# Layer 0's attention norms in a decoder kernel: variance from ScalarE's squares instead of VectorE's batch statistics

**Profiler page.** How to read it: one execution, slowest core, us unless ns; L and a number is a source line. 1 busy time by engine, 2 the same in 40 slices (tenths; PEclk the granted TensorE clock), 3 DMA queues, 4 the chain that set the end, 5 groups by cost and what they waited for, 6 DMA issues and landing times. The chain is left out here.

```text
span 1297.4 us, 34332 instructions; the slowest of 8 cores (1273.4 to 1297.4 us)
## 1 busy us (share of the span) xinstructions
PE 1071.7 (83%) x14970; PEld 677.4 (52%) x14970; DVE 989.5 (76%) x1465; ACT 655.7 (51%) x964; POOL 381.7 (29%) x301
## 2 busy tenths in 40 slices
PE   5789999988999889993899999976628997956577
PEld 3456666655666666662444444434415665624464
DVE  3998888846788788875776479989973696979764
ACT  2555555565565566542222279879932553423221
POOL 1465555532324433442000022214620011114420
PEclk9898888888889899876799999996758997977589
DMA  6111111130122211101210033262428368411100
GB/s 150 50 51 50 51 50 34 49 101 19 48 74 67 74 58 44 37 19 50 58 41 9 1 106 96 93 185 97 154 58 240 101 200 224 136 27 53 53 11 17
DMA packets 55441, 98.50 MB, mean 76 GB/s; under 512 B 14492, under 2 KB 17660, under 8 KB 53916
## 3 DMA queue, kind: packets, MB, share of 16 engines
q1 hardware_dynamic: 55292, 96.31, 25.3%
HBM read 75.58 MB, written 20.71 MB: 74 GB/s over the span
## 5 line engine op out<-in xcount | busy, mean ns | idle before, releaser
L1836 PE MATMUL f0g_ps_w<-f0x_xqT,f0u_wgu 128*128 128x512 f16 (+1 forms) x1056 | 233.3, 381 | 6.1 <-ACT f0g_up L1898 4.7
L1836 PEld LDWEIGHTS f0g_ps_w<-f0x_xqT,f0u_wgu 128*128 128x128 f16 (+1 forms) x1056 | 105.6, 101 | 129.1 <-ACT f0g_up L1898 7.7
L1457 POOL TENSOR_TENSOR a_pr<-a_pr,a_cross_rs 128x1024 f32<-128x1024 f32 x32 | 60.5, 1910 | 152.2 <-DVE a_cross_rs L1322 152.2
L2115 POOL TENSOR_SCALAR f_inner<-f0g_gate_count,f0g_gate_par 128x512 f32<-128x512 uint16 (+1 forms) x44 | 33.7, 767 | 216.0 <-ACT f0g_gate_count L1888 216.0
L1154 ACT ACTIVATE a_pr<-a_sc 128x1024 f32<-128x1024 f32 x32 | 33.8, 1058 | 108.2 <-DVE a_sc L1312 108.0
L941 PEld LDWEIGHTS a_ps_s<-a_kp,a_full 32*64 32x64 f32 x4096 | 73.6, 148 | 26.4 <-issue 26.2
L941 PE MATMUL a_ps_s<-a_kp,a_full 32*64 32x32 f32 x4096 | 78.6, 231 | 8.6 <-issue 8.6
L825 PE MATMUL a_ps_qkv<-a_w_all,f0w_wd 128*128 128x256 f16 (+1 forms) x384 | 79.6, 368 | 7.1 <-DVE f0w_wd L57 7.1
L1308 DVE TENSOR_REDUCE a_cross_mx<-a_ps_s 128x32 f32<-128x1024 f32 x32 | 39.1, 1222 | 45.7 <-PE a_ps_s L941 45.6
L1877 ACT ACTIVATE f_inner<-f0g_ps_w 128x512 f32<-128x512 f32 (+1 forms) x44 | 26.2, 597 | 90.9 <-PE f0g_ps_w L1836 90.9
L2001 DVE TENSOR_REDUCE f0g_gate_ends<-f_inner 128x1 f32<-128x512 f32 (+1 forms) x44 | 30.1, 684 | 46.0 <-ACT f_inner L1877 45.8
(11 more groups left out here) (338 smaller groups left out, 2688.1 us busy)
## 6 DMA issues: line engine op xcount, KB each, us to landing
up_scratch<-f0g_up SPq DMA_DIRECT2D x40, 256.0 KB, 2.8
f0x_xqT<-up_scratch SPq DMA_DIRECT2D x10, 1024.0 KB, 4.8
x_after<-a_xn SPq DMA_DIRECT2D x32, 256.0 KB, 2.2
h_stage<-in_latent_q SPq DMA_DIRECT2D x8, 1024.0 KB, 9.0
h_stage<-in_latent_o SPq DMA_DIRECT2D x8, 1024.0 KB, 8.5
a_xt<-in_x SPq DMA_DIRECT2D x16, 256.0 KB, 3.5
a_xt<-x_after SPq DMA_DIRECT2D x16, 256.0 KB, 2.8
f0u_xg<-x_after SPq DMA_DIRECT2D x16, 256.0 KB, 2.9
```

The source lines that it names most:

```text
L1457: nc.gpsimd.tensor_tensor(part, part, cross.per_row(cross.rs, g).unsqueeze(2).broadcast_to([P, 2 * cross.SLOTS, cross.SPAN]), ALU.mult).th ...
L1836: mm = pe.matmul(ps_w[0:r, bank, :], wgu[:, a, m, c, it * P:it * P + r], xqT[:, g, b, c, :], start=(c, a, b) == products[0], stop=(c, a, b ...
```

**Old kernel.**

| | us |
|---|---|
| median of 3 runs | 1298.52 (1293.37 to 1374.95) |
| span of the profiled execution, slowest core (core 4) | 1297.4 |
| spans of the 8 cores | 1273.4 to 1297.4 |

**Task.**

```python
def _layernorm(x, axis=-1, eps=1e-05):
    m = jnp.mean(x, axis=axis, keepdims=True)
    v = jnp.var(x, axis=axis, keepdims=True)
    return (x - m) / jnp.sqrt(v + eps)

x = _layernorm(x + _L0_attn_ref(x, ...))             # 32 heads of 16, sequences of 64
x = _layernorm(x + _L0_xattn_ref(x, ctx_4096, ...))  # 8 heads of 8, windows of 16

# in _L0_ffn_ref, for each of the three weights, blocks of 32:
scale = jnp.maximum(jnp.max(jnp.abs(wb), axis=-1, keepdims=True) / qmax, 1e-12)   # qmax = 7
wq = jnp.clip(jnp.round(wb / scale), -qmax - 1, qmax) * scale
```

**Modification.** In the norms of layer 0's two attentions the residual also sums its output (`accum_out`). POOL makes the negative mean of the sum, ACT squares `y` minus the mean with a sum of its own, and POOL makes variance plus epsilon, the power and the shift of it. DVE's three statistics instructions go. ACT's squares stand first in the turn of the first stage, ahead of `keep_probs`; in the second stage they stand between `keep_k` and `keep_v`. POOL's part stands at the head of the turn, ahead of `rotated`; before, it stood at the end of the turn ahead of it, so that its neighbours in POOL's order stay the same. The rounding of a weight piece is one DVE pass instead of two: the clip to -8 and 7 is left out (the scale is the block's largest magnitude over 7).

```diff
@@ Norm
+    def mean(self, pool, turn):
+        pool.wait_ge(self.y_ready, turn + self.ahead)
+        self.nc.gpsimd.tensor_scalar(self.minus_mean[:, :], self.total[:, :], -1.0 / D, 0.0, ALU.mult, ALU.add).then_inc(self.mean_ready, 1)
+
+    def squared_on_scalar(self, act, turn):
+        act.wait_ge(self.mean_ready, turn)
+        self.wait_for_copy(act, turn)
+        self.nc.scalar.activation(self.xn(turn), self.y[:, :], ACT.Square, bias=self.minus_mean[:, :], accum_out=self.squares[:, :]
+                                  ).then_inc(self.squared, 1)
+
+    def root_and_shift_of_squares(self, pool, turn, m_half):
+        pool.wait_ge(self.squared, turn)
+        self.nc.gpsimd.tensor_scalar(self.ve[:, :], self.squares[:, :], 1.0 / D, EPS, ALU.mult, ALU.add).then_inc(self.ve_ready, 1)
+        self.root(pool, turn, m_half)
+        pool.wait_ge(self.rstd_ready, turn)
+        self.nc.gpsimd.tensor_tensor(self.shift[:, :], self.minus_mean[:, :], self.rstd[:, :], ALU.mult).then_inc(self.shift_ready, 1)
@@ rounded_steps (STEPS = 5 instead of 6)
-        self.nc.vector.tensor_scalar(flat, flat, MAGIC, MAGIC + 7.0, ALU.add, ALU.min).then_inc(self.step, 1)
-        dve.wait_ge(self.step, n * self.STEPS + 5)
-        self.nc.vector.tensor_scalar(flat, flat, MAGIC - 8.0, MAGIC, ALU.max, ALU.subtract).then_inc(self.step, 1)
+        self.nc.vector.tensor_scalar(flat, flat, MAGIC, MAGIC, ALU.add, ALU.subtract).then_inc(self.step, 1)
@@ ACT, first stage
                 for t in TURNS[:-1]:
+                    if real(t - 2):
+                        norm.squared_on_scalar(act, t - 2)
                     if real(t - 1):
                         keep_probs(t - 1)
                     if real(t - 2):
@@ ACT, second stage
                     if cross.real(t + 2):
                         keep_k(t + 2)
+                    if cross.real(t - 2):
+                        if t - 2 > 2:
+                            act.wait_ge(cross.ends_ready, t - 4)
+                        norm.squared_on_scalar(act, NT + t - 2)
                     if cross.real(t):
                         keep_v(t)
@@ DVE, both stages: residual(...) and cross_residual(...) with accum_out=norm.total[:, :], and
-                        norm.moments(dve, t - 1)
...
-                        norm.moments(dve, NT + t - 2)
...
@@ POOL, first stage
                 for t in TURNS[:-1]:
+                    if real(t - 2):
+                        norm.mean(pool, t - 2)
+                        norm.root_and_shift_of_squares(pool, t - 2, m_half)
                     if real(t + 2):
                         rotated(t + 2)
...
-                    if real(t - 1):
-                        norm.root_and_shift(pool, t - 1, m_half)
@@ POOL, second stage
                     if cross.real(t - 2):
-                        norm.root_and_shift(pool, NT + t - 2, m_half)
+                        norm.mean(pool, NT + t - 2)
+                        norm.root_and_shift_of_squares(pool, NT + t - 2, m_half)
```

More of the change, by code:

```diff
@@ L110, in __init__ @@
         self.shift = s.sb("shift", [P, 1])
+        self.total = s.sb("total", [P, 1])
+        self.minus_mean = s.sb("minus_mean", [P, 1])
+        self.squares = s.sb("squares", [P, 1])
+        self.mean_ready = s.sem("mean_ready")
+        self.squared = s.sem("squared")
         self.shift_ready = s.sem("shift_ready")
@@ L237 @@
     BLK = 32
-    STEPS = 6
+    STEPS = 5
     NAME = "blocks"
@@ L1216, in _ @@
                         blocks.high(act, split_piece(t))
+                norm.squared_on_scalar(act, NT - 1)
                 keep_probs(NT)
@@ L1222, in _ @@
                 cross_exps(1, 1)
+                norm.squared_on_scalar(act, NT)
                 for t in cross.TURNS[2:]:
@@ L1241, in _ @@
                     if cross.real(t - 2):
-                        if t - 2 > 2:
-                            act.wait_ge(cross.ends_ready, t - 4)
                         norm.normed_on_scalar(act, NT + t - 2)
@@ L1302, in residual @@
                     nc.vector.scalar_tensor_tensor(norm.y[:, :], bank("y", turn).rearrange("p c n -> p (c n)"), SPLIT ** -2,
-                                                   xt[:, turn % XR, :], ALU.mult, ALU.add).then_inc(norm.y_ready, 1)
+                                                   xt[:, turn % XR, :], ALU.mult, ALU.add, accum_out=norm.total[:, :]).then_inc(norm.y_ready, 1)
                 def cross_softmax_a(turn, g):
@@ L1336, in cross_residual @@
                     dve.wait_ge(norm.xn_ready, NT + turn - 1)
-                    nc.vector.scalar_tensor_tensor(norm.y[:, :], cross.bank("y", turn), cross.bias[:, 3:4], xt[:, (NT + turn) % XR, :], ALU.add, ALU.add
-                                                   ).then_inc(norm.y_ready, 1)
+                    nc.vector.scalar_tensor_tensor(norm.y[:, :], cross.bank("y", turn), cross.bias[:, 3:4], xt[:, (NT + turn) % XR, :], ALU.add, ALU.add,
+                                                   accum_out=norm.total[:, :]).then_inc(norm.y_ready, 1)
                 def ends(turn):
@@ L1400, in _ @@
                 residual(NT)
-                norm.moments(dve, NT)
                 cross_softmax_b(1)
@@ L1423, in _ @@
                         own_heads(t - 1, 1)
-                norm.end(dve, 2 * NT)
                 dve.wait_ge(cross.ends_ready, NT)
@@ L1469, in _ @@
                         blocks.low(pool, split_piece(t - 1))
-                    if real(t - 1):
-                        norm.root_and_shift(pool, t - 1, m_half)
-                norm.root_and_shift(pool, NT, m_half)
+                norm.mean(pool, NT - 1)
+                norm.root_and_shift_of_squares(pool, NT - 1, m_half)
+                norm.mean(pool, NT)
+                norm.root_and_shift_of_squares(pool, NT, m_half)
                 cross_normalised(1)
```

**Estimate beforehand.** The prediction took TensorE (PE), not VectorE, to hold both attention stages. It added 10 us for the first stage and took off 4 us for the second from 1298.5 us: about 1304 us, range 1288 to 1320.

**Outcome.** The kernel now needs 1.5% more time.

The changed kernel took 1318.67 us (median of 5, 1312.76 to 1324.78) against 1298.52 us. The ratio is 1.0147, 95% interval 1.0094 to 1.0201: about 19 us slower by the ratio. Some executions of every kernel are slower at a lower clock; the ratios leave them out and the medians don't, so that the two don't divide exactly. The profiled execution's span is 1314.6 us on its slowest core; the mean of the eight spans rose from 1287.8 to 1305.7 us.

What follows compares the result with a forecast made beforehand.

Steps and rivals of the forecast that it cites:

- the sum of +6 us: Whole kernel: +10 us in the first stage and -4 us in the second, on 1298.5 us, about 1304 us.
- a saving that the sum put at next to nothing: VectorE, both stages: 0.69 us statistics and about 0.5 us more saved per turn, 0.69 us rounding per piece, mostly worth nothing.
- squares in front of the copy waiting for POOL behind a low half: First stage: ScalarE's squares, ahead of its copy of the turned probabilities, wait for POOL's mean behind a low half; +10 us.
- The other turns: First-stage turns in which POOL computes no low half: POOL is idle there, and they cost nothing.
- 1.2 to 1.5 us in each of about seven turns, +10 us in all: First stage: attend matmuls begin about 1.2 us later, later copies and scores 1.5; about 7 such turns, +10 us.
- What VectorE saves is mostly worth nothing: Both attention stages: PE, busy 366.84 of 400 us, holds them, not VectorE (321.95), so VectorE's savings bring little.
- Second stage, -4 us: Squares find the mean ready, push ScalarE by 0.85 us; VectorE comes 2 us earlier; PE's wait, at most 5.1 us, shrinks.

**Why the time was longer, and where the prediction's sum went wrong.**

**The main cause.** In the first stage ScalarE's squares wait for a mean that POOL computes, in its order, only behind the scaling and the low half of a weight piece. ScalarE's copy of the turned probabilities queues behind the squares, and PE's transposes of the next weight piece wait for the copy. In each of the six turns in which that happens PE stood idle for about 3.7 us (22.0 us in all). With the 0.19 us mean moved ahead of the piece's work on POOL and nothing else, the first stage fell from 238.1 to 216.6 us and the kernel from 1318.67 us (ratio 1.0147 to the kernel before) to 1292.73 us (0.9979); with the first stage's norm put back it fell to 213.6 us and 1293.84 us (0.9969). So the new norm cost the stage 24.5 us, 21.5 of them through POOL's queue, and the one-pass rounding gave back 11.2 us (213.4 us with it alone, against 224.6; some 2 us of them are a higher granted clock in that execution, by an estimate from the two cores that had 0.97 before and fell by 9.4 us). 24.5 less 11.2 is the net 13.5 us of the stage, to within 0.2.

**The time: 1304 us predicted, in 1288 to 1320; measured 1318.67.** The time is just inside the range, and within 2% of before as forecast, but the sum of +6 us was three times too small. That the time fell inside the range is luck: the cost in the first stage was more than twice the one in the sum, and a saving that the sum put at next to nothing hid a good part of it.

**The mechanism, squares in front of the copy waiting for POOL behind a low half: right.** It was in the sum, with its place and its releaser, for turns with a piece only. The other turns cost little, where the sum had nothing: in one of them POOL had been idle, the mean began 0.1 us after the residual's sum, and PE waited 0.30 us for the copy. With the mean moved, the new norm left 3.0 us in the whole stage (216.6 against 213.6 us).

**Its size, 1.2 to 1.5 us in each of about seven turns, +10 us in all: mis-sized.** Moving the mean took 21.5 us out of the stage, which is 3.6 us for each of the six turns. I let the copy's delay run into PE's attend matmuls, which in the kernel before began 2.2 us behind the copy's end, and didn't follow PE to the weight piece's transposes ahead of them:

```profile
215.38 1.22 PE L355 MATMUL a_ps_s<-keep_ident,a_rnd 128*128 128x128 f32 x8
```

These wait for the same copy, which had ended at 214.31 there, and left about 1.1 us of slack; they began 1.15 us ahead of the attend matmuls. I also took POOL to be free 0.7 us sooner for the shorter rounding while the rest stood still. The residual comes behind the rounding, so it moved too: residual's end to low half's end is 3.5 us in both traces. And PE reached the transposes sooner, 2.9 us behind the residual's end instead of 3.5: its twelve projection matmuls in between took 2.75 us at a granted clock of 1.00, and 3.33 us at 0.81 in the kernel before. The 1.2 us forecast and these three, 1.15, 0.7 and 0.7, make some 3.7 us, and PE stood 3.5 to 3.7 us at the transposes.

**PE's lower clock after the idle time was not in the sum.** The changed kernel's windows around one stall, core 4 (the clock is the number behind POOL's):

```profile
217.40:220.20 2.80, 2.78 (x14) 1.09 (x12) 2.48 (x2) 0.00 (x0) 2.80 (x2) 1.00 0.33 94
220.20:223.60 3.40, 0.00 (x0) 0.00 (x0) 1.62 (x3) 2.61 (x4) 2.31 (x6) 0.92 0.00 0
223.60:225.50 1.90, 1.84 (x8) 1.57 (x8) 0.00 (x0) 0.67 (x1) 1.90 (x4) 0.50 0.20 75
225.50:227.00 1.50, 1.50 (x65) 1.41 (x64) 0.00 (x0) 1.19 (x2) 1.50 (x1) 0.68 0.21 79
```

On the window's figures PE ran at 1.00 (2.4 GHz), did nothing for 3.4 us, and was then granted 0.50 (1.2 GHz) for the 1.9 us of the transposes. They took 1.94 us for eight, against 1.07 us in the run with the mean moved, where the clock stayed at 1.00. The Trainium skill says in "TensorE: Matmul & The Clock Gate", Part 1, that an idle array is gated to 1.2 GHz and that activity releases it; the trace agrees (0.50 after 3.4 us of idleness). It is not the same behind every stall: on core 4 the transposes took 1.94 us behind four of the six, 1.06 and 1.12 behind the other two, and the attend matmuls behind them 1.57 to 1.96 us in all six, against 1.17. Together that is about 8 us, added up from these rows.

**"What VectorE saves is mostly worth nothing": wrong.** PE's 366.84 busy us of 400 were read as a bound. They were those of a core that was granted 0.85 over 60 to 310 us and had its first stage in 228.1 us; a core at 0.95 took 223.3 us, only 2% less, and waited instead, 10.1 us of it for the copy of the turned piece. The rounding's 0.7 us a piece lay on the chain that these waits hang on, and alone made the kernel 0.65% faster (1286.97 us, ratio 0.9935, interval 0.9901 to 0.9969). The two errors had opposite signs, and that is what kept the forecast inside its range.

**Second stage, -4 us: wrong in sign.** The stage's length is unchanged (308.6 and 308.8 us), but two things cancel in it. With the rounding alone it took 301.8 us; with the new norm of that stage added, 306.6 us. The squares stand ahead of ScalarE's first head, which VectorE then waits for: 25.2 us with the new norm against 14.8 us without, and PE's wait for the head products, which the sum had shorter, is 10.9 us instead of 3.6 (core 4). So the norm cost this stage about 5 us where 4 were to be won. That is read from one profiled execution of each, in which single cores spread by 8 us; the times point the same way (1293.84 against 1286.97 us), but their intervals overlap.

**What to carry to other kernels.**

An instruction put at the head of an in-order engine's turn brings its whole wait with it: before placing it, list what its input waits behind on the engine that makes it, and what stands behind it on its own. A tiny operation that another engine waits for belongs ahead of the producer's long ones, here worth 21.5 us for 0.19 us of work. And when a bound is read from busy shares, compare two cores with different clocks: where both take nearly as long, the engine alone isn't the bound.

**What the runs showed of the hardware.**

An accumulated sum is a second instruction: 0.08 us on VectorE behind the residual (whose own 0.68 us didn't change), 0.19 us on ScalarE behind the squares' 0.72. The Trainium skill says of VectorE, in "VectorE: DVE Perf Modes", "Two Vector instructions with no wait between them", that such an operation "is two instructions, the main one and an accumulator read"; the trace shows both. In the kernel before, core 4 was granted 0.81 from 100 to 240 us with PE busy for 135.52 of the 140, and 0.81 also in single stretches of 1.2 and 1.5 us: a value between the levels of 1.2 and 2.4 GHz that held, and not a mean of the two. Twelve matmuls of 512 columns took 3.33 us there, against 2.75 us in the changed kernel at 1.00. Over 70 to 280 us of that execution cores 2 to 5 had 0.84 and the other four 0.94 to 0.97; in the changed kernel all had 0.90 to 0.93. The stages of cores 2 to 5, where the clock rose, grew by 9.6 to 12.2 us, those of the other four, where it fell, by 13.5 to 16.6. So the mean of 13.5 us holds some clock that was won on one half of the cores. Why the clock was lower on them before is not shown.
